# Token indices of the experts: counts spread by TensorE through PSUM instead of broadcast from DRAM

### Which function is being tuned?

```python
x = x + layernorm(attention(layernorm(x)))
h = layernorm(x)                                            # [b, 2048, 1024]
probs = softmax((silu(h @ router_w1) @ router_w2).transpose(0, 2, 1), axis=-1)
weights, idx = top_k(probs, 256)                            # for each expert
weights = weights / (weights.sum(-1, keepdims=True) + 1e-9)
g = h[idx]                                                  # gather
y = (silu(g @ w1) * (g @ w2)) @ w3                          # w1, w2: 1024x2048, w3: 2048x1024, f32
out = zeros.at[idx].add(y * weights[..., None])             # scatter-add
x = x + layernorm(out)
```

### What was edited?

The store and the broadcasts are gone. For each expert TensorE multiplies the counts by columns of the identity matrix, each broadcast to 128 columns: each of the expert's 8 rows of 256 counts then stands on all 128 partitions of PSUM. That is done in two halves of 4 rows (1024 f32 columns), and each half takes one turn of the two `pS` buffers. VectorE makes two passes over each half, reading PSUM, and adds the halves. The first expert's halves come ahead of the first gather; those of expert e + 2 are computed within expert e, behind its products 1 and 3 (before: VectorE passes behind 3 and 6), and those of experts 1 and 2 in the first one. `s_cbf` moves to a place of its own.

```diff
-        y.wait_ge(sel_v, 1)
-        y.dma_start(d_cnt.ap().rearrange("e (s t) -> (e s) t", s=8), s_cbf[:]).then_inc(sel_st, 16)
-        y.wait_ge(sel_st, 16)
-        counts_load(y, 0)
         y.wait_ge(sel_v, 2)
         y.dma_start(d_wgt.ap().rearrange("(p t) o -> p (t o)", p=128), s_wt[:]).then_inc(sel_st, 16)
-        counts_load(y, 1)
-
-    def counts_load(y, e):
-        if e >= 1:
-            y.wait_ge(idx_v, e)
-        y.dma_start(s_cbc[:], d_cnt.ap()[e:e + 1, :].to_broadcast([128, T])).then_inc(cb_ld, 16)
...
     def ffn_sync(y):
...
-            if k == 9 and e + 2 < E:
-                counts_load(y, e + 2)
...
+    def counts_behind(e, p):
+
+        if e == 0:
+            return (1 + p // 2, p % 2) if p < 4 else None
+        return (e + 2, p // 2) if p in (1, 3) and e + 2 < E else None
+
+    ITEMS = [("c", (0, 0)), ("c", (0, 1)), ("x", 0)]
...
+    def counts_spread(t, e, half):
+
+        i = ITEM[("c", (e, half))]
+        item_free(t, i)
+        if e == 0:
+            t.wait_ge(sel_v, 1)
+        for k in range(4):
+            row = 8 * e + 4 * half + k
+            mm = t.matmul(pS[i % 2][:, k * 256:(k + 1) * 256], s_identb[:, row:row + 1].to_broadcast([128, 128]),
+                          s_cbf[:], start=True, stop=True)
+        mm.then_inc(cb_mm, 1)
+
+    def indices_half(v, e, half):
+
+        v.wait_ge(cb_mm, 2 * e + half + 1)
+        src = pS[ITEM[("c", (e, half))] % 2]
+        v.drain()
+        for k in range(2):
+            le = v.tensor_scalar(s_junk[:], src[:], s_j[:, k:k + 1], None, ALU.is_le, ALU.add,
+                                 accum_out=s_idxf[:, 2 * half + k:2 * half + k + 1])
+            if k == 0:
+                v.drain()
+        le.then_inc(cb_v, 1)
+        v.drain()
+        if half == 1:
+            v.tensor_add(s_idxf[:, 0:2], s_idxf[:, 0:2], s_idxf[:, 2:4])
...
     def ffn_tensor(t):
+        counts_spread(t, 0, 0)
+        counts_spread(t, 0, 1)
         gather_transposes(t, 0)
         for e in range(E):
             for p in range(8):
                 gate_value(t, e, p)
                 if 8 * e + p >= 1:
                     down(t, 8 * e + p - 1)
+                if counts_behind(e, p):
+                    counts_spread(t, *counts_behind(e, p))
```

More of the change, by code:

```diff
@@ L100, in build_program @@
     d_x2n = nc.dram_tensor("d_x2n", [T, D], BF16, kind="Internal")
-    d_cnt = nc.dram_tensor("d_cnt", [E, T], BF16, kind="Internal")
     d_wgt = nc.dram_tensor("d_wgt", [E * T, 1], F32, kind="Internal")
@@ L126, in build_program @@
     s_j = sb("s_j", [128, 2], F32)
-    s_idxf = sb("s_idxf", [128, 2], F32)
+    s_idxf = sb("s_idxf", [128, 4], F32)
     s_idx = sb("s_idx", [128, 2 * E], I32)
@@ L187, in build_program @@
     s_one = at(191, "s_one", [128, 256], F32)
-    s_cbf = at(192, "s_cbf", [128, 256], BF16)
+    s_cbf = at(204, "s_cbf", [128, 256], BF16)
     s_wt = at(193, "s_wt", [128, 256], F32)
@@ L197, in build_program @@
     s_y = [at(186 + 4 * i, f"s_y{i}", [128, D], F32) for i in range(2)]
-    s_junk = at(194, "s_junk", [128, T], BF16)
-    s_cbc = at(198, "s_cbc", [128, T], BF16)
+    s_junk = at(194, "s_junk", [128, 1024], BF16)
     s_fa = [at(4 * i, f"s_fa{i}", [128, D], F32) for i in range(8)]
@@ L236, in build_program @@
     cnt_v = sem("cnt_v"); cnt_t = sem("cnt_t"); sel_st = sem("sel_st"); out_ok = sem("out_ok")
-    cb_ld = sem("cb_ld"); idx_v = sem("idx_v")
+    cb_mm = sem("cb_mm"); cb_v = sem("cb_v"); idx_v = sem("idx_v")
     g_ld = [sem("g_ld0"), sem("g_ld1")]; rg_ld = [sem(f"rg_ld{i}") for i in range(RING)]
@@ L1170, in gather @@
                 g.wait_ge(x2n_st[tt], 16 * NT // 4)
-            g.wait_ge(sel_st, 32)
+            g.wait_ge(sel_st, 16)
         if e >= 2:
@@ L1229, in build_program @@
             ITEMS.append(("p", 8 * e_ + p_))
+            if counts_behind(e_, p_):
+                ITEMS.append(("c", counts_behind(e_, p_)))
             if p_ == 5 and e_ + 1 < E:
@@ L1232, in build_program @@
     ITEM = {k: i for i, k in enumerate(ITEMS)}
+    def counts_spread(t, e, half):
[21 more added lines that the diff above has]
+            v.tensor_add(s_idxf[:, 0:2], s_idxf[:, 0:2], s_idxf[:, 2:4])
+            v.drain()
+            v.tensor_copy(s_idx[:, 2 * e:2 * e + 2], s_idxf[:, 0:2])
+            v.tensor_scalar(s_idw[:, 2 * e:2 * e + 2], s_idxf[:, 0:2], float(e * T), None, ALU.add
+                            ).then_inc(idx_v, 1)
+            v.drain()
     def item_free(t, i):
@@ L1238, in item_free @@
                 t.wait_ge(h_v, k + 1)
+            elif kind == "x":
+                t.wait_ge(xg_ev, 2 * k + 2)
             else:
-                t.wait_ge(xg_ev, 2 * k + 2)
+                t.wait_ge(cb_v, 2 * k[0] + k[1] + 1)
     def ffn_tensor(t):
+        counts_spread(t, 0, 0)
+        counts_spread(t, 0, 1)
         gather_transposes(t, 0)
@@ L1330, in ffn_vector @@
     def ffn_vector(v):
-        indices(v, 0)
+        indices_half(v, 0, 0)
+        indices_half(v, 0, 1)
         gather_evict(v, 0)
-        indices(v, 1)
         for q in range(8 * E):
@@ L1342, in ffn_vector @@
                 scale_out_v(v, e - 1)
[L1343 to L1346, removed]
+            if counts_behind(e, p):
+                indices_half(v, *counts_behind(e, p))
             if p == 5 and e + 1 < E:
```

### What does the profiler show before the change?

How to read it: one execution, slowest core, us unless ns; L and a number is a source line. 1 busy time by engine, 2 the same in 40 slices (tenths; PEclk the granted TensorE clock), 3 DMA queues, 4 the chain that set the end, 5 groups by cost and what they waited for, 6 DMA issues and landing times.

```text
span 2641.1 us, 32475 instructions; the slowest of 8 cores (2615.6 to 2641.1 us)
## 1 busy us (share of the span) xinstructions
PE 1920.5 (73%) x10930; PEld 1086.7 (41%) x10930; DVE 1292.8 (49%) x1752; ACT 1032.9 (39%) x1304; POOL 235.7 (9%) x329
## 2 busy tenths in 40 slices
PE   3878777887878788786684635977877778777870
PEld 1434333343433334342231323745655555555650
DVE  4577677667767766777663544211221122111216
ACT  3567666766776676676421200101100011101114
POOL 0000000000000000001000001112011111111100
PEclk9999999999999999998996856989888898889995
DMA  9499999797997979779998795999999999999957
GB/s 281 56 112 117 111 108 120 98 112 95 114 110 100 116 98 116 98 96 145 113 122 144 136 169 123 239 242 244 252 241 235 234 238 243 228 248 252 248 131 269
DMA packets 63951, 432.78 MB, mean 164 GB/s; under 512 B 11184, under 2 KB 11600, under 8 KB 34160
## 3 DMA queue, kind: packets, MB, share of 16 engines
q0 software_dynamic: 29600, 243.70, 67.0%
q1 hardware_dynamic: 34192, 187.01, 22.6%
HBM read 611.10 MB, written 170.07 MB: 296 GB/s over the span
## 4 chain that ended last, share of the span: by engine, by line
PE 35%; DMA 19%; DVEq 16%; DVE 15%; another core or an unknown queue 6%; issue 5%; ACT 2%; ACTq 1%; POOL 0%; SPq 0%; POOLq 0%
DMA s_ring<-d_cpy 10%; PE pS L1277 9%; DVEq L717 7%; DVE s_acc L718 5%; DMA s_cbc<-d_cnt 5%; PE pY L1296 5%; PE pS L469 4%; DVEq L754 4%; PE pM L544 4%; PE pO L523 4%; DMA d_x2n<-s_x2n 3%; PE pO L502 3%; PE pM L549 2%; DVEq L720 2%
## 5 line engine op out<-in xcount | busy, mean ns | idle before, releaser
L612 ACT ACTIVATE s_e<-pS,s_bias 128x1024 bf16<-128x1024 f32 x512 | 567.4, 1114 | 288.9 <-PE pS L469 286.4
L1277 PE MATMUL pS<-s_xgT,s_ring 128*128 128x256 bf16 x4096 | 509.2, 285 | 133.4 <-DMA s_ring<-d_cpy 132.3
L1277 PEld LDWEIGHTS pS<-s_xgT,s_ring 128*128 128x128 bf16 x4096 | 414.8, 102 | 230.2 <-issue 146.7
L523 PE MATMUL pO<-s_e,s_v 128*128 128x512 bf16 x1024 | 309.5, 409 | 170.4 <-DVE s_e L755 168.7
L1307 ACT ACTIVATE s_gs<-pS 128x512 bf16<-128x512 f32 x128 | 76.4, 597 | 751.7 <-PE pS L1277 751.7
L718 DVE TENSOR_TENSOR s_acc<-s_acc,s_e 128x1024 f32<-128x1024 f32 x256 | 313.6, 1225 | 86.5 <-ACT s_e L612 69.4
L1340 DVE TENSOR_TENSOR s_h<-pS,s_gs 128x512 bf16<-128x512 f32 x128 | 87.5, 690 | 513.5 <-PE pS L1277 513.5
L469 PE MATMUL pS<-s_q,s_k 128*128 128x512 bf16 x1024 | 321.6, 398 | 7.2 <-ACT s_e L612 6.0
L1296 PE MATMUL pY<-s_ring,s_h 128*128 128x512 bf16 x1024 | 263.2, 404 | 59.9 <-DVE s_h L1340 44.8
L544 PE MATMUL pM<-s_xnT,s_w 128*128 128x512 bf16 x896 | 250.0, 387 | 29.5 <-DVE s_cmax L772 28.6
L523 PEld LDWEIGHTS pO<-s_e,s_v 128*128 128x128 bf16 x1024 | 97.2, 103 | 342.0 <-issue 266.9
(11 more groups left out here) (198 smaller groups left out, 1570.9 us busy)
## 6 DMA issues: line engine op xcount, KB each, us to landing
d_cpy<-w POOLq DMA_DIRECT2D x126, 1024.0 KB, 14.7
s_ring<-d_cpy SPq DMA_DIRECT2D x126, 1024.0 KB, 49.1
s_ring<-w POOLq DMA_DIRECT2D x66, 1024.0 KB, 21.7
s_xs<-x SPq DMA_DIRECT2D x16, 512.0 KB, 17.8
d_acc<-s_zero SPq DMA_DIRECT2D x8, 1024.0 KB, 23.1
s_xr<-x SPq DMA_DIRECT2D x16, 512.0 KB, 33.9
s_cbc<-d_cnt SPq DMA_DIRECT2D x16, 512.0 KB, 41.6
s_fa<-d_acc SPq DMA_DIRECT2D x16, 512.0 KB, 6.7
```

Source lines behind the costliest of these rows:

```text
L523: mm = t.matmul(pO[:, u * 512:(u + 1) * 512], s_v[:, v0 + u * 128:v0 + (u + 1) * 128], s_e[:, e0:e0 + 512], start=(kt == 0), stop=(kt == 15))
L612: s.activation(s_e[:, (n % NE) * 1024:(n % NE + 1) * 1024], pS[n % 2][:], AF.Exp, bias=s_bias[h % 2][:], scale=SCALING).then_inc(ex, 1)
L1277: mm = t.matmul(pS[i % 2][:, m * 512 + u * 256:m * 512 + (u + 1) * 256], w[:, (f0 + u) * 1024 + j * 128:(f0 + u) * 1024 + (j + 1) * 128], ...
```

### What were the times without the change?

| what | before |
|---|---|
| median (lowest to highest) of 3 runs | 2640.46 us (2636.73 to 2706.83) |
| profiled execution, span of its slowest core | 2642.67 us, 2641.1 us |
| spans of the 8 cores | 2615.6 to 2641.1 us |
| busy: TensorE matmul, VectorE, ScalarE | 73%, 49%, 39% of the span |
| broadcasts of counts (`s_cbc<-d_cnt`) | 16 of 512.0 KB, median 41.6 us from issue to landing |
| weights from the copy (`s_ring<-d_cpy`) | 126 of 1024.0 KB, 49.1 us |
| counting passes on VectorE (line 1215) | 32 of 2346 ns, 75.1 us in all |
| idle time of VectorE ahead of them | 170.3 us, 168.3 us of it ended by the broadcasts |
| share of the chain that ended last: `s_cbc<-d_cnt` | 5% |

### What was predicted before the run?

The prediction took transfers to bound the kernel where the change acts: 2640 us less 26 to 32 for broadcasts and 5 before the first gather gives about 2608, stated as 2610 us, range 2592 to 2630 us.

### Faster or slower?

The edit saved 1.4% of the run time.

The changed kernel takes 2601.70 us (median of 4 runs, 2595.81 to 2606.40) against 2640.30 us: 38.6 us less, ratio 0.9859 with a 95% interval of 0.9830 to 0.9888. The 2706.83 us among the times before is a disturbed execution, and such executions enter no comparison here.

A forecast was written before the change was run, and what follows sets the result against it.

The forecast's parts named there:

- The main cause: Experts' stage: transfers saturate it, so removing 15 broadcasts of 512 KB shortens its end by 26 to 32 us.
- the 45.73 us that the chain gave to one broadcast: Experts' stage: this chain time per broadcast is not regained whole, because the queues carried weights meanwhile.
- The mis-sized term: Experts' stage: 15 broadcasts cost about 25.7 us at 306 GB/s, or 32 us at the stage's mean of 232 GB/s.
- lost at the stage's end: End of experts' stage: some freed transfer time may be lost while TensorE works off the last weights; 2610 instead of 2608 us.
- Before the first gather: Ahead of the first gather: a few matmuls replace the store and load that hold VectorE, saving about 5 us.
- The rival on the slower side: Gate and value PSUM buffers: 32 halves hold TensorE for 75 us, giving 2684 us; slower by over 2% had chance 0.04.
- The added matmuls: Experts' work on TensorE: 8 more matmuls per expert, 128 costing about 14 us, with TensorE staying below the transfers.

The follow-up runs named there:

- the 512 KB of other rows: Changed kernel plus one unread 512 KB transfer per expert, reading 128 different 4 KB pieces of the bf16 weights copy: 2632.40 us, ratio 0.9969 to the kernel before.

### Why was the prediction right, and where it was short?

The prediction gave 2610 us in a range of 2592 to 2630 us; 2601.7 us was measured.

**The main cause** was named rightly: transfer time in a stage that 16 DMA engines fill. In the mean of the cores the experts' stage fell from 952.3 to 920.9 us; it moved 222.9 MB before and 215.6 MB after, both at 234.1 GB/s, so the 14 broadcasts that are gone from it (7.3 MB) account for the 31.4 us. With the 512 KB broadcasts put back, read by nobody and waited for by nobody, the kernel took 2625.81 us against 2625.10 us before the change on that chip. With a 1 KB transfer in their place, and VectorE waiting for it, it took 2585.59 us there and kept the saving. Two unread broadcasts for each expert cost 81.9 us on another chip. The Trainium skill, "DMA: Bandwidth & Descriptors", section "Issuing engines are not separate DMA queues", says that transfers run on the same 16 engines and interleave, whoever issues them. The trace agrees: in the kernel with the unread broadcasts SyncE's queue takes 50.8% and GpSimd's 49.0% of the engines. Where the broadcasts are gone, GpSimd's queue moved 71.77 MB in the same 780 us instead of 68.29, so it took up part of what SyncE's queue gave up.

**The waits were worth nothing that could be measured.** The prediction didn't count the 45.73 us that the chain gave to one broadcast as a gain, since weights moved meanwhile, and that held. VectorE's 163.2 us of waiting for broadcasts vanished, and its waits for the gate and value products, which wait for weights, are 114.7 us longer. With the broadcasts, VectorE's wait (95.6 us) and SyncE's hold put back together, the kernel took 2620.58 us, no more than the 2625.81 us with unread broadcasts alone.

**The mis-sized term is the price of one broadcast.** The sum put 15 broadcasts at 26 to 32 us, the lower end from the 306 GB/s of the hardware queue's own occupancy (1.71 us each). Its upper end has a slip: 15 x 0.524 MB at the stage's 232 GB/s are 33.9 us, not 32. With 5 us for the stretch ahead, the sum as written gives 2603 to 2609 us; the forecast of 2610 us took the upper end of that and a little more, on the ground that some freed time may be lost at the stage's end. Measured are 31.4 us for the 14 in the stage, 2.24 us each, which is 234 GB/s, the stage's whole rate. That was the price to use, not one queue's. Nothing was lost at the end: in the last 60 us of the stage the DMA share was 0.55 before and 0.57 after, in the mean of the cores. Why the price is not the queue's own 306 GB/s isn't settled; reading distinct pieces of DRAM instead of one row 128 times cost as much.

**Before the first gather** 5 us were forecast and 3.4 us came in the mean of the cores. On the slowest cores the first counting pass starts 3.98 us after the last scan's start instead of 8.2 us, but four passes of 1.28 us with their gaps last 5.6 us where two of 2.35 us took 4.7 us, and the halves have to be added.

**The slowest core** gained one to seven us more than the mean of the cores, which the prediction had no term for. In the profiled executions before and after the mean fell by 32.2 us and the slowest core by 39.5 us. On a second chip the mean fell by 35.9 us and the slowest core by 37.0 us (10 executions before, of 2632 to 2644 us, and 3 after). So the measured 38.6 us are the 34.8 us of stage and stretch ahead, and a remainder that changes with the executions compared. Why the cores draw together wasn't tested.

**The rival on the slower side,** that the turns of counts in PSUM hold TensorE, didn't occur. TensorE waits for the ring of weights in the changed kernel and in no listed wait for VectorE's counting; VectorE waits 43.6 us for the spread counts. The wait of the down projections for the product of gate and value, 44.8 us before, is gone from the list. The added matmuls were forecast at 14 us of TensorE; 120 of the 128 took 18.0 us in the stage, and the stage did not become longer by them.

### What carries over to other kernels?

Where the DMA share of a stage is 1.00, price a removed transfer by its bytes over the whole stage's rate, all queues together (here 0.524 MB at 234 GB/s, 2.24 us), and not by its share of the chain (5% of 2641 us would be 132 us) or by its consumer's idle time (163.2 us). A good sign that this applies is a rate that the change leaves as it was. To tell bytes from waits, put the transfer back unread, and then put a small one back with the wait, and see in the trace how much of the wait came back. Work that moved to engines with slack, here 128 matmuls and 7 us more of VectorE's passes (82.2 us instead of 75.1 us), cost nothing that these runs show.

### What did the runs show of the hardware that had not been expected?

A transfer of 1 KB in SyncE's queue took 41.3 us in the median from issue to landing, as long as a broadcast of 512 KB before the change (41.6 us). In this full queue the time to landing was not set by the transfer's own bytes, and so it is no measure of what the transfer costs: the 1 KB transfers left the saving whole.

The cores of an execution lay closer together in the changed kernel. The slowest core stood above the mean of the cores by 9.4 and 9.5 us there (4 and 3 executions on two occasions), by 14.7 us before on chip A (18 executions) and by 10.7 us before on chip B (10). With the 512 KB of other rows it was 9.8 us (9), so bytes alone don't explain it, and on chip B the difference is small.
